# Next batch's setup in pieces over chunks 0, 1 and 8, mixed tiles on three single banks, pseudo-inverse on two

## The diff under test

The setup of batch b+1 is cut up. In chunk 0 of batch b: text rows turned, landmark sums, and the projection of text queries and keys. In chunk 1: landmark projections and the text values. In chunk 8: the coefficient transposes, with their copies to SBUF shared by ScalarE and VectorE. Behind chunk 8: the masked tables `ql_bd` and `kl_bd`, and the query table. For the fourth batch the masked tables and the query table stay in its own setup. What the setup still does for batches 1 to 3 is the landmark scores, the turned text queries and keys, the split of `g3` and the landmark softmax. The coefficient parts on VectorE go one chunk earlier, the points of a batch are loaded earlier, and ScalarE takes the sines ahead of the copy of `xt`.

In the mixed part a tile of half 0 used one pair of banks (6, 7), one exponential of 1024 columns; it now uses two of the three single banks 6, 7, 2, with one exponential of 512 columns for each. The products of the pseudo-inverse, which had banks 0, 1 and 2, alternate on banks 0 and 1.

```diff
-        EXPS = 2 * HALF_EXPS
+        EXPS = 3 * HALF_EXPS
         PVS = NT // 4 + 1
+        TILE_BANKS = (6, 7, 2)
...
-        G_ORDER = ((g3, 6), (g1, 2))
+        G_ORDER = ((g3, 0), (g1, 2))
...
+        COEF_AHEAD = (0, 1, 2, 3, 4, 5, 6, 8, 7)
+
+        def coef_bank(b, i):
+
+            if first(b):
+                return COEF_BANKS[i % 4]
+            return i % 2 if i < 6 else 2
...
+            def coefficient_rows(b, i):
+
+                act.wait_ge(S["coef_ps"], coef_count(b, i))
+                w = 512 if i < CH else P
+                act.activation(coef_t[:, 512 * i:512 * i + w], psb(coef_bank(b, i))[:, 0:w], ACT.Copy).then_inc(S["coef_act"], 1)
...
+                if not last:
+                    sines(b + 1)
                 act.wait_ge(S["xt_ps"], b + 1)
                 act.activation(xt, pinv_bank(0), ACT.Copy).then_inc(S["xt_sb"], 1)
...
+                for e in range(2):
+                    act.wait_ge(S["s3_pe"], EXPS * b + 2 * m + e + 1)
+                    bank = ps[:, TILE_BANKS[(2 * m + e) % 3], :]
...
+                    a = 2 * m % 8
+                    act.activation(p3[:, a:a + 2, 256 * e:256 * e + 256], bank.rearrange("p (n c) -> p n c", n=2),
+                                   ACT.Exp).then_inc(S["s3_exp"], 1)
...
                         elif s == "square":
-                            copy(y2t, 0, 1.0)
+                            copy(y2t, here, 1.0)
...
-                            copy(ym, 0, 0.25)
-                            copy(yt, 1, 0.25)
-                            copy(vt, 2, 0.25)
+                            copy(ym, here, 0.25)
+                            copy(yt, other, 0.25)
+                            copy(vt, here, 0.25)
...
             def chunk(b, k, par, w, prev, before, i=0):
+                ahead = b + 1 < NB and k == CH
+                text = b + 1 < NB and k == 0
                 group(b, k, 0, 0, w)
                 group(b, k, 0, 1, w)
+                if text:
+                    text_turned(b + 1)
                 if prev:
                     u_copy(b, k - 1, 1, 1 - par, 512)
+                if ahead:
+                    coefficient_rows(b + 1, 0)
                 group(b, k, 0, 2, w)
                 group(b, k, 0, 3, w)
                 if before:
                     out_copy(b, k - 2, par, 0, i)
+                if ahead:
+                    coefficient_rows(b + 1, 2)
...
+            def masked(b, dst, src, ready):
+
+                dve.wait_ge(S["qkl_sb"], 1)
+                dve.wait_ge(S["qkx_sb"], b + 1)
+                mask = con("mask8").rearrange("p (h o) -> p h o", o=1).to_broadcast([P, 8, LM])
+                for half in range(2):
+                    ins = dve.tensor_tensor(dst[:, half, :, :],
+                                            src[:, half, :].rearrange("p (o j) -> p o j", o=1).to_broadcast([P, 8, LM]),
+                                            mask, ALU.mult)
+                ins.then_inc(S[ready], 1)
...
+                    own[0, 3] = [lambda: coefficients(b + 1)]
+                    own[0, 2] = [lambda: text_bias(b + 1)]
+                    own[CH - 1, 0] = [landmark_coefficient_parts]
+                    own[CH - 1, 1] = [lambda: residual_coefficient_parts(True)]
...
                 normalise(b, CH, 1, 0, P)
                 if b == NB - 2:
                     turned_rows(0)
+                elif not last:
+                    masked(b + 1, ql_bd, qlt, "qlbd_ready")
+                    masked(b + 1, kl_bd, klt, "klbd_ready")
+                if not last:
+                    coefficient_rows(b + 1, CH - 1)
...
+            def text_part(b, o, a, n, ready):
+
+                pe.wait_ge(S["txnt_sb"], b + 1)
+                for k in range(2):
+                    ins = pe.matmul(o, txn_t[:, k, :], wq[:, k, a:a + n], start=k == 0, stop=k == 1)
+                ins.then_inc(S[ready], 1)
...
+            def coefficients_ahead(b, i):
+
+                if i == 0:
+                    pe.wait_ge(S["tc_ready"], b + 1)
+                elif i in (2, 4):
+                    pe.wait_ge(S["coef_act"], 5 * b + i // 2)
+                elif i in (3, 5):
+                    pe.wait_ge(S["coef_dve"], 4 * b + i // 2)
+                elif i == 6:
+                    pe.wait_ge(S["p1_ready"], 8 * C9 * b)
+                elif i > 6:
+                    pe.wait_ge(S["coef_act"], 5 * b + (4 if i == CH else 5))
+                coefficient_rows(b, i)
+
...
+            def landmark_projections(b):
+
+                pe.wait_ge(S["qkx_bias"], b + 1)
+                pe.wait_ge(S["lm_sb"], b + 1)
+                a = 0 if first(b) else 256
+                for n in range(4):
+                    o = ps[:, 2 if first(b) else 6, a + LM * n:a + LM * n + LM]
+                    pe.matmul(o, m4[:, 128 * n:128 * n + 128], lm_c[:, :], start=True, stop=False)
+                    ins = pe.matmul(o, qkv_x[:, 128 * n:128 * n + 128], sb_member[:, NT, :], start=False, stop=True)
+                ins.then_inc(S["qkl_ps"], 1)
...
+            def query_table(b):
+
+                pe.wait_ge(S["coef_act"], 5 * b + (5 if first(b) else 3))
+                pe.wait_ge(S["qlbd_ready"], b + 1)
+                for hh in range(2):
+                    for e in range(2):
+                        ins = pe.matmul(ps[half_rows(e), 0, 256 * hh:256 * hh + 256], mt[:, 2 + hh, :],
+                                        half_of(ql_bd, hh, e), start=True, stop=True)
+                ins.then_inc(S["g_ps"], 1)
+
+            def setup_sequence(b):
+
+                if first(b):
+                    setup_first(b)
+                if first(b) or b == NB - 1:
+                    query_table(b)
+                pe.wait_ge(S["klbd_ready"], b + 1)
+                pe.wait_ge(S["coef_dve"], 4 * b + 4)
+                for hh in range(2):
+                    for h in range(2):
+                        heads = kl_bd[:, hh, :, :].rearrange("p (a h) j -> p h a j", h=2)[:, h, :, :]
+                        ins = pe.matmul(ps[half_rows(h), 1, 256 * hh:256 * hh + 256], qlt[:, hh, :], heads, start=True,
+                                        stop=True)
+                ins.then_inc(S["s2_ps"], 1)
                 for n in range(4):
                     ins = pe.transpose(ps[:, 5, 128 * n:128 * n + 128], qkv_x[:, 128 * n:128 * n + 128], ident)
                 ins.then_inc(S["qkxt_ps"], 1)
-
...
+                def halves(m):
+
                     if m == 0:
-                        pe.wait_ge(S["g3_shift"], 2 * b + i + 1)
+                        pe.wait_ge(S["g3_shift"], 2 * b + 1)
+                        pe.wait_ge(S["g_ready"], 2 * b + 2)
                     else:
-                        pe.wait_ge(S["s3_exp"], EXPS * b + HALF_EXPS * i + m - (1 if i else 0))
-                    bank = PAIR_BANKS[m % 2] if i else 6
-                    if m < NT // 2:
-                        for n in (2 * m, 2 * m + 1):
-                            for e in range(2):
-                                ins = scores3(n, i, e, bank)
+                        pe.wait_ge(S["s3_exp"], EXPS * b + 2 * m - 1)
+                    banks = [TILE_BANKS[(2 * m + e) % 3] for e in range(2)]
+                    for n in (2 * m, 2 * m + 1) if m < NT // 2 else (NT,):
+                        for e in range(2):
+                            ins = scores3(n, 0, e, banks[e])
+                            if n == min(2 * m + 1, NT):
+                                ins.then_inc(S["s3_pe"], 1)
...
-                        product(0, ym, yt)
+                        product(k % 2, ym, yt)
...
-                        product(1, y2t, y7)
+                        product(1 - k % 2, y2t, y7)
...
-                        if k == 0:
-                            pe.wait_ge(S["g_ready"], 2 * b + 2)
                         if k < ITERS - 1:
-                            product(0, yt, qm)
-                            product(1, qm, yt)
+                            product(k % 2, yt, qm)
+                            product(1 - k % 2, qm, yt)
+                            copied(act_n[0] + 1)
                             act_n[0] += 2
                             dve_n[0] += 1
-                        product(2, qm, vt if k else xt)
+                        product(k % 2, qm, vt if k else xt)
                         act_n[0] += 1
...
                 scores(b, k, 0, (0, 1), w, text)
+                ahead = b + 1 < NB
+                turned = ahead and k == CH
                 if k == 0:
                     landmark_values(b, 1)
                 else:
+                    if ahead and k == 1:
+                        pe.wait_ge(S["qkx_bias"], b + 2)
                     values(b, k - 1, 1, 512)
+                if ahead and k == 0:
+                    text_turned(b + 1)
+                if turned:
+                    coefficients_ahead(b + 1, 0)
+                    coefficients_ahead(b + 1, 1)
                 next_rows(1)
                 scores(b, k, 0, (2, 3), w, text)
```

(90 more changed lines are left out.)

203 lines of the change are left out of this document (107 added, 96 removed).

## The computation

```python
h = path_tokens(x, kernel, bias)              # (4, 4096, 256): two products of 16 sines and cosines, then @ kernel
h = concatenate([h, txt], axis=1)             # 4224 tokens
q, k, v = heads(layernorm(h) @ Wqkv + bqkv)   # 16 heads of 16
q_l, k_l = means of 66 tokens of q, k         # 64 landmarks
attn1, attn2, attn3 = softmax(q k_l^T), softmax(q_l k_l^T), softmax(q_l k^T)
V = attn2
for _ in range(6):                            # pseudo-inverse of attn2
    KV = attn2 @ V
    V = 0.25 * V @ (13 I - KV @ (15 I - KV @ (7 I - KV)))
h = h + (attn1 @ (V @ (attn3 @ v))) @ Wout + bout
h = h + expert_layer(layernorm(h))            # 8 experts, top 2, on batch 0's first 2048 tokens
```

## Baseline

| | |
|---|---|
| time, median of 3 runs | 1119.5 us (1116.01 to 1120.82) |
| profiled execution, its own time | 1126.27 us |
| its span | 1123.4 us |
| mean granted clock of TensorE | 0.931 of full speed |
| busy: PE, PEld | 947.6 us (84%), 512.1 us (46%) |
| busy: DVE, ACT, POOL | 706.2 us (63%), 509.9 us (45%), 247.4 us (22%) |
| chain that ended last, by engine | PE 52%, DVE 20%, issue 5%, ACT 4% |

### One profiled run, no edit

The page is one execution under the profiler, slowest core; times in us unless marked ns, Lnnn a source line. Parts: engine busy times, 40 slices in busy tenths (PEclk is TensorE's granted clock), DMA queues, the critical chain, the costliest instruction groups (busy, mean ns, idle before and its releaser), DMA issues.

```text
span 1123.4 us, 23208 instructions
## 1 busy us (share of the span) xinstructions
PE 947.6 (84%) x10044; PEld 512.1 (46%) x10044; DVE 706.2 (63%) x1115; ACT 509.9 (45%) x831; POOL 247.4 (22%) x349
## 2 busy tenths in 40 slices
PE   3568898999787887998778979989999967887998
PEld 1346442345563422345545323456666645532345
DVE  7878634885685348875966378842323396636984
ACT  1034564564335555552345645533333323563553
POOL 6514000000550000003750004603545220001220
PEclk9588998999888989999789989999999999997999
DMA  8000000001200001013030003334666310001342
GB/s 339 6 1 2 2 1 1 38 39 57 87 2 2 2 1 38 39 57 106 2 95 2 1 1 120 143 121 144 216 206 200 139 42 3 3 1 38 116 138 80
DMA packets 27919, 73.89 MB, mean 66 GB/s; under 512 B 5285, under 2 KB 6569, under 8 KB 27690
## 3 DMA queue, kind: packets, MB, share of 16 engines
q1 hardware_dynamic: 19754, 48.29, 11.8%
q0 software_dynamic: 8064, 24.13, 6.8%
HBM read 36.22 MB, written 36.18 MB: 64 GB/s over the span
## 4 chain that ended last, share of the span: by engine, by line
PE 52%; DVE 20%; issue 5%; ACT 4%; DMA 1%; POOL 0%; SPq 0%; DVEq 0%; ACTq 0%
PE ps L1800 7%; PE ps L1633 7%; DVE arena L1168 5%; DVE m3part L1091 4%; PE ps L1903 4%; PE ps L1919 4%; PE ps L1620 3%; PE ps L1780 3%; PE ps L1784 3%; PE ps L1593 2%; PE ps L1731 2%; ACT prob L800 2%; PE ps L1586 2%; PE ps L1763 2%; DVE r_all L1192 2%
## 5 line engine op out<-in xcount | busy, mean ns | idle before, releaser
L1168 DVE TENSOR_REDUCE arena<-ps 128x16 bf16<-128x1024 f32 x132 | 161.0, 1220 | 88.5 <-PE ps L1731 78.4
L1091 DVE TENSOR_REDUCE m3part<-ps 128x2 f32<-128x1024 f32 x128 | 154.3, 1221 | 59.3 <-PE ps L1586 59.2
L842 ACT ACTIVATE prob<-ps 128x512 f32<-128x512 f32 (+1 forms) x288 | 147.8, 560 | 60.5 <-PE ps L1763 54.7
L800 ACT ACTIVATE prob<-ps 128x1024 f32<-128x1024 f32 x128 | 126.6, 1023 | 74.8 <-PE ps L1593 74.6
L1633 PE MATMUL ps<-arena 64*64 64x64 f32 x3840 | 136.7, 228 | 6.5 <-DVE arena L1135 3.1
L1633 PEld LDWEIGHTS ps<-arena 64*64 64x64 f32 x3840 | 125.9, 142 | 29.5 <-issue 12.7
L809 ACT ACTIVATE arena<-ps 128x512 f32<-128x512 f32 x96 | 56.9, 596 | 90.0 <-PE ps L1633 89.0
L464 POOL TENSOR_TENSOR arena<-xb,sb_const 128x512 f32<-128x512 f32 x7 | 7.7, 1097 | 390.9 <-DMA xb<-x 390.7
L902 ACT ACTIVATE prob<-ps 128x512 f32<-128x512 f32 x96 | 52.0, 595 | 81.2 <-PE ps L1903 81.2
L1586 PE MATMUL ps<-coef_t,g 64*128 64x512 bf16 x256 | 52.1, 425 | 41.0 <-DVE m3part L1091 34.9
L855 ACT ACTIVATE out_sb<-ps 128x512 f32<-128x512 f32 x64 | 38.2, 597 | 95.2 <-PE ps L1800 95.2
(11 more groups left out here) (293 smaller groups left out, 1427.9 us busy)
## 6 DMA issues: line engine op xcount, KB each, us to landing
out<-out_sb SPq DMA_DIRECT2D x32, 512.0 KB, 2.7
rows_dram<-o_even SPq DMA_DIRECT2D x12, 512.0 KB, 8.2
y_dram<-prob SPq DMA_DIRECT2D x12, 512.0 KB, 3.3
arena<-out SPq DMA_DIRECT2D x6, 512.0 KB, 5.3
ql_bd<-rows_dram SPq DMA_DIRECT2D x6, 512.0 KB, 5.4
kl_bd<-rows_dram SPq DMA_DIRECT2D x6, 512.0 KB, 5.5
arena<-out SPq DMA_DIRECT2D x8, 256.0 KB, 2.9
out<-arena SPq DMA_DIRECT2D x8, 256.0 KB, 2.0
```

The costliest lines, as they stand in the source:

```text
L800: act.activation(p3[:, a:a + 2, :].rearrange("p n (e c) -> p e n c", e=2), ps[:, bank:bank + 2, :].rearrange("p e (n c) -> p e n c", n=2), ...
L842: act.activation(p1[:, g, pp, 0:w], ps[:, 2 + pp % 2, 0:w], ACT.Exp).then_inc(S["p1_ready"], 1)
L1091: ins = dve.tensor_reduce(m3part[:, p:p + 2, u % CH], ps[:, bank:bank + 2, :], AX.X, ALU.max)
L1168: dve.tensor_reduce(halves[:, :, MAXROW:MAXROW + 8], ps[:, 0:2, :].rearrange("p a (h c) -> p a h c", c=LM), AX.X, ALU.max).then_inc(S["s1m ...
```

## A guess before measuring

TensorE's program order was taken to set the end around the change. Three boundaries gave about 19 us and the mixed part 5 us, in sum 24 us, so 1,096 us, range 1,080 to 1,113 us.

## Measured

New time over old: 0.9908, so faster.

The change takes the kernel from 1119.5 us to 1107.75 us (medians of five executions each; 1116.01 to 1120.82 before, 1106.5 to 1109.4 after). The ratio is 0.9908 with a 95% interval of [0.9882, 0.9934]: faster by 0.9%, where 2.1% was forecast.

A forecast was written before the change was run, and what follows sets the result against it.

The forecast's parts named there:

- What the change takes off between two batches: Setup between batches: about 15.8 us with nothing of the old batch left would fall to 5 to 6 us, 10 us less.
- I take 3 us per boundary as not absorbed: Pieces moved into chunks 0, 1 and 8: TensorE's room there absorbs all but 3 us per boundary, 7 us net.
- 19 us were forecast: Three boundaries together: 7 us net at each between batches, 5 to 6 us net behind the expert layer.
- New waits, named as the way to the other side: Chunks 0, 1 and 8: pieces sharing banks stall the three engines' alternation, ending near 1,125 us; slower had chance 0.05.
- 8 us of stretch per boundary: Chunks holding the pieces: new waits on shared banks would lengthen them by 8 us per boundary, in the slower case.
- the loss of 2 us per batch in the pseudo-inverse on two banks: Pseudo-inverse in the mixed part: two banks would add 2 us per batch, in the slower case.
- 32 us given back: Slower case in sum: stretched chunks and the two-bank pseudo-inverse give back 32 us, ending near 1,125 us.
- The mixed part, 5 us by about half of the wait for ScalarE: Mixed part: three single banks remove perhaps half of TensorE's wait for exponentials, 1 to 2 us per batch, 5 us in four.
- the 16.9 us that the forecast halved: Mixed part before the change: TensorE's whole wait for ScalarE's exponentials of 1,023 ns on one pair of banks, as forecast.

## Looking back

### Why the prediction was right in direction and off by half

The forecast was 1,096 us, 23.5 us less than before; the gain measured is 11.75 us. The range of 1,080 to 1,113 us and the direction held. The main cause of the small gain: a piece moved into the chunks cost its whole matmul time there. Chunks 0, 1, 2 and 8 of the three batches got 27.8 us longer, where the forecast had 9 us. The boundaries, which gave 8.9 us more than forecast, made up for about half of the excess.

- **What the change takes off between two batches: right, and undersized.** Forecast was 10 us less at each of two boundaries, and 8 to 9 us less behind the expert layer, before the pieces' cost. The stretch from the old batch's text output to the new batch's first maximum unit went from 16.35 and 15.18 to 2.05 us, and behind the expert layer from 16.99 to 7.00 us: 37.4 us in all, against 28 to 29.
- **"I take 3 us per boundary as not absorbed": this step failed, and it is the main cause.** The forecast counted on idle time of TensorE in chunks 0, 1 and 8 that the pieces would fill. The chunks grew from 164.5 to 192.3 us, 9.3 us per boundary (8.7 to 8.9 in three other kernels with the same pieces). The idle time was there, 27.9 us, and 26.5 us of it stayed. With the pieces at the same places, but part of their matmuls left out, TensorE had 16.1 us less to do in these chunks, they took 15.2 us less, and the kernel took 1092.05 us, 1.4% less than with the change: the work came back nearly whole. TensorE and VectorE run in program order, and TensorE's waits in these chunks are for VectorE or ScalarE at fixed points of that order. In chunk 0 TensorE waited 1.69 us ahead of the mixed values, while VectorE took the maximum of the row scores just computed; the turned text rows were put ahead of these scores and so put the maximum off as well, and the wait was still 1.48 us. Net of the chunks, the three boundaries gave 9.6 us where 19 us were forecast.
- **New waits, named as the way to the other side: right in kind, smaller in size.** The landmark sums stand behind a new wait of 1.33 us for VectorE, once per batch. With the sums behind the values instead, and the text projection at the chunk's end, the kernel took 1101.55 us, 0.64% less than with the change, and chunks 0 to 2 took 8.0 us less: 4.0 us are that wait, 1.8 us a wait of 0.61 us per batch that the text projection now fills, and the rest goes with the granted clock and the spread of the profiles. The forecast's 8 us of stretch per boundary came true; the loss of 2 us per batch in the pseudo-inverse on two banks did not show: the mixed parts with it got shorter. (32 us given back would end at 1,127.5 us by the forecast's own numbers, and not near 1,125 us.)
- **The mixed part, 5 us by about half of the wait for ScalarE: right, with some luck in the size.** With the mixed part alone put back the kernel took 1113.91 us, 0.5% more than with the change; the wait of the score tiles for the exponentials of half 0 was 12.4 us, with the change 6.8 us, and the mixed parts were 3.5 us longer. But the 16.9 us that the forecast halved are not the mixed part's alone: 5.5 us of them belong to the last part, which the change leaves as it is. And two halves cost ScalarE 0.17 us more than one exponential (twice 595 ns for 1,023 ns), not 0.1 us.
- **Not foreseen:** the first part of the landmark stage grew by 4.2 us in all four batches together, by 2.8 us in the first and 2.0 us in the last, while the two between got 0.1 and 0.5 us shorter. VectorE's order ahead of the softmax and the place of the sines did not bring it back (40.7 and 39.8 us, against 38.0 us before in batch 0). VectorE does two operations there that stood in the setup before (1.1 us), GpSimd works beside it for longer and the granted clock is lower; how much each costs stays open. In the other direction chunks 0 to 2 of the last batch, which hold no pieces, got 4.2 us shorter at a higher granted clock (0.79 to 0.90): luck, so far as the forecast goes.

### What to carry to other kernels

Work moved from a serial stretch into a pipelined one is only free if it stands, in its engine's program order, between the instruction that starts the other engine's work and the one that waits for it; a share of idle time in the stage is no such place. So price a moved piece at its full duration (nearly all of it came back here), subtract only a wait that a row shows behind its new place and that does not move with it, and check what the piece must itself wait for there. If a new wait can be had away by moving the piece behind the next independent matmuls, or an old one filled by putting a piece in front of it in this way, try that first: here the two gave back 7 us at no work.

### What the runs showed of the hardware

Chunk 0 of batch 1 by windows, before the change:

```profile
406.30:419.60 13.30, 9.43 (x69) 4.30 (x70) 5.68 (x10) 4.84 (x9) 0.00 (x0) 0.74 0.00 1
```

after it:

```profile
402.80:421.30 18.50, 13.52 (x139) 6.79 (x140) 6.64 (x14) 5.54 (x11) 0.00 (x0) 0.72 0.00 1
```

and with the sums behind the values:

```profile
398.70:413.50 14.80, 11.54 (x140) 5.59 (x140) 6.46 (x14) 5.54 (x11) 0.00 (x0) 0.88 0.01 2
```

Behind the waits for `w` (1.47 to 1.69 us) and `z_bd` (1.33 us) TensorE was granted its lower level (1.2 of 2.4 GHz) and the sums took 1.94 us, in all three batches. Behind the values they took 1.07 us at the upper level in batch 1, and 1.64 and 1.68 us in the other two, at mean granted clocks of 0.62 and 0.60. What sets the level is not shown: chunk 0 had 0.74 to 0.75 before, with one of the two waits, 0.72 to 0.81 with both and 0.79 to 0.89 with the sums moved. The Trainium skill, "TensorE: Matmul & The Clock Gate", section "Loop structure matters more than you think", says that the loop nest decides whether matmuls stay at the upper level, with matmuls following one another without gaps as the good case; this trace agrees in part: before the change chunk 2, with TensorE idle for 0.12 us, had a granted clock of 1.00 in all three batches, and chunk 0, with 3.7 to 3.9 us idle, 0.74 to 0.75, but after it chunk 2 of batch 2 had 0.87 with the same 0.12 us.

What the clock is worth is seen in chunks 0 to 2 of batch 3, where the change altered nothing, before and after:

```profile
1006.32:1046.34 40.02, 30.96 (x194) 10.97 (x194) 25.94 (x39) 16.55 (x31) 5.67 (x6) 0.79 0.11 37
994.29:1030.15 35.86, 26.80 (x194) 10.38 (x194) 25.89 (x39) 16.26 (x31) 5.67 (x6) 0.90 0.13 41
```

The same 194 matmul instructions were busy for 30.96 and 26.80 us, and TensorE was idle for 9.06 us in both: the whole difference of 4.16 us goes with the granted clock.

On PSUM banks, the wait of the tiles for their exponentials fell from 12.4 to 6.8 us with three single banks, and an exponential of 512 columns for each, in place of one pair with one exponential. The Trainium skill, "Perfetto Trace Analysis", section "Matmuls", has it that independent groups should rotate through different banks so that the copy out of one overlaps the next group's matmuls; the trace agrees by those numbers, which do not tell the third bank from the halved exponentials.
